# Fourteen idle products ahead of the first transposes in place of eleven, and six more behind them

## What was changed

`keep_clock(8)` and `keep_clock(3)` become `keep_clock(14)`. Between `turn_x(0)` and `project_v(0)` a `keep_clock(6)` is added: six more idle products in the same bank. `project_v(0)` writes that bank (bank_d) too, with its first product starting a new sum.

```diff
-            keep_clock(8)
-            keep_clock(3)
+            keep_clock(14)
             turn_x(0)
+            keep_clock(6)
             project_v(0)
             project_q(0)
             project_k(0)
```

## What the kernel has to compute

```python
x = x + mixer(layernorm(x), ...)          # conv, q/k/v, gates, scan, group norms, output product
x = x + attention(layernorm(x), ctx, ctx) # 32 query heads, 8 key/value heads of width 8
x = x + experts(layernorm(x), ...)        # router, 8 experts (top 2 of 2 groups) and a shared one
```

```python
m = jnp.mean(x, -1, keepdims=True); v = jnp.var(x, -1, keepdims=True)
xn = (x - m) / jnp.sqrt(v + eps)
q = _l2norm((xn @ Wq.T).reshape(...)); k = _l2norm((xn @ Wk.T).reshape(...)); v = (xn @ Wv.T).reshape(...)
```

## Baseline

| | before |
|---|---|
| time, median of 2 runs | 168.06 us (168.03 to 168.08) |
| the profiled execution's own time | 167.94 us |
| its span on the slowest core, core 0 | 166.1 us |
| spans of cores 0 to 7 | 166.1, 160.4, 165.7, 163.4, 160.9, 165.4, 164.2, 166.0 us |
| mean granted PE clock of cores 0 to 7 | 0.774, 0.807, 0.781, 0.787, 0.799, 0.773, 0.788, 0.780 |
| PE busy, core 0 | 155.4 us, 94% of the span |
| VectorE (DVE), ScalarE (ACT), GpSimd (POOL) busy | 111.5, 79.9, 42.7 us |
| PE's share of the chain that ended last | 86% |
| granted PE clock on core 0, 8 to 12, 12 to 16, 16 to 20, 20 to 24 us | 1.00, 0.81, 0.75, 0.61 |
| the same, 24 to 28, 28 to 32, 32 to 36, 36 to 40 us | 0.81, 0.81, 0.56, 0.80 |

### Its profile

One profiled execution on the slowest core, in us unless ns is written; L12 is line 12 of the kernel. 1 busy time (PEld: TensorE's weight loads), 2 busy tenths in 40 slices (PEclk: granted clock), 3 DMA queues, 4 the chain that ended last, 5 costly groups with the idle time before them and its releaser, 6 DMA issues.

```text
span 166.1 us, 2960 instructions; the slowest of 8 cores (160.4 to 166.1 us)
## 1 busy us (share of the span) xinstructions
PE 155.4 (94%) x981; PEld 115.7 (70%) x981; DVE 111.5 (67%) x301; ACT 79.9 (48%) x176; POOL 42.7 (26%) x82
## 2 busy tenths in 40 slices
PE   6799999998989699994999999999999999999992
PEld 2388878986768344553787777666888888888871
DVE  1396759759789796579479896708746576445572
ACT  3348668952492836751625435764123422332440
POOL 5330010000114200004005201840984434644100
PEclk9998668758678755786578888888888888888887
DMA  5899999000000000000000000000000000000001
GB/s 83 254 287 311 337 338 323 32 0 0 0 0 4 0 0 0 0 4 0 2 0 0 4 0 0 2 4 0 0 6 0 0 34 4 32 0 0 4 0 63
DMA packets 3534, 8.83 MB, mean 53 GB/s; under 512 B 544, under 2 KB 1952, under 8 KB 3520
## 3 DMA queue, kind: packets, MB, share of 16 engines
q1 hardware_dynamic: 3520, 8.65, 16.8%
HBM read 8.12 MB, written 0.52 MB: 52 GB/s over the span
## 4 chain that ended last, share of the span: by engine, by line
PE 86%; DVE 6%; DMA 2%; POOL 2%; ACT 1%; issue 1%; SPq 0%; DVEq 0%
PE bank_b L864 14%; PE bank_c L1168 13%; PE bank_a L864 13%; PE bank_b L896 6%; PE bank_a L896 4%; PE bank_b L1085 3%; PE bank_a L1085 3%; PE bank_b L1032 3%; PE bank_c L896 3%; PE bank_a L934 3%; PE bank_d L896 2%; DMA x_in<-in_x 2%; PE bank_d L934 2%; PE bank_c L951 2%; PE bank_d L876 2%; PE bank_c L1062 2%
## 5 line engine op out<-in xcount | busy, mean ns | idle before, releaser
L1168 PE MATMUL bank_c<-wfd_h,work 128*128 128x256 f16 x112 | 22.6, 305 | 0.0
L420 POOL TENSOR_TENSOR work<-work 128x256 f16<-128x256 f32 x23 | 15.8, 690 | 22.6 <-ACT work L688 22.3
L688 ACT ACTIVATE work<-work 128x256 f16<-128x256 f32 x28 | 11.4, 413 | 12.0 <-PE bank_c L1168 9.3
L411 POOL TENSOR_TENSOR work<-work 128x256 f32<-128x256 f32 x17 | 12.3, 733 | 14.7 <-ACT work L671 12.2
L1644 DVE SCALAR_TENSOR_TENSOR work<-work,bank_a 128x256 f32<-128x256 f32 x14 | 5.9, 419 | 13.4 <-ACT work L677 13.3
L1168 PEld LDWEIGHTS bank_c<-wfd_h,work 128*128 128x128 f16 x112 | 11.6, 108 | 3.5 <-issue 1.1
L378 POOL TENSOR_SCALAR rs<-mv 128x1 f32<-128x1 f32 x12 | 2.7, 223 | 41.3 <-DVE mv L1379 41.0
L677 ACT ACTIVATE work<-bank_b 128x256 f32<-128x256 f32 x14 | 5.4, 382 | 15.7 <-PE bank_b L864 15.7
L864 PE MATMUL bank_b<-work,wfu_h 128*128 128x256 f16 x56 | 12.6, 314 | 0.0
L864 PE MATMUL bank_b<-work,wfg_h 128*128 128x256 f16 x56 | 12.6, 314 | 0.0
L677 ACT ACTIVATE work<-bank_a 128x256 f32<-128x256 f32 x14 | 5.3, 382 | 14.9 <-PE bank_a L864 14.9
(11 more groups left out here) (206 smaller groups left out, 387.9 us busy)
## 6 DMA issues: line engine op xcount, KB each, us to landing
stage<-in_wfg SPq DMA_DIRECT2D x2, 896.0 KB, 12.8
stage<-in_wfu SPq DMA_DIRECT2D x2, 896.0 KB, 15.0
stage<-in_wfd SPq DMA_DIRECT2D x2, 896.0 KB, 14.0
wqkv<-in_wqkv SPq DMA_DIRECT2D x3, 256.0 KB, 4.9
x_in<-in_x SPq DMA_DIRECT2D x4, 128.0 KB, 4.3
out_y<-x SPq DMA_DIRECT2D x4, 128.0 KB, 1.7
wgate<-in_wgate SPq DMA_DIRECT2D x1, 272.0 KB, 6.5
ctxs<-in_ctx SPq DMA_DIRECT2D x2, 128.0 KB, 6.6
```

The source lines that it names most:

```text
L411: pool.tensor_tensor(ff_w[k % 2][i], ff_u[k % UPS][i], wx[i], ALU.mult).then_inc(weighted.sem, 1)
L420: pool.tensor_tensor(hid_l[k % 2][i], src, hid_h[k % 2][i], ALU.subtract).then_inc(hid_low.sem, 1)
L688: act.activation(hid_h[k % 2][i], src, ACT.Copy).then_inc(hid_high.sem, 1)
L1168: ins = pe.matmul(bank_c[i][:, t * DM:(t + 1) * DM], h[k % 2][i][:, tile(t)], w[:, k, :], start=first and t == 0, stop=last, skip_group_ch ...
```

## Expected

PE was taken to bound the kernel, hardly resting from 8 us on; a head delay of +0.80 to +1.36 us, less a fifth to a half, left +0.4 to +1.1 us: 168.7 us, range 166.9 to 170.2.

## On the chip

New time over old: 1.006, so slower.

| | before | after |
|---|---|---|
| time, median | 167.99 us (42 runs, 167.07 to 169.19) | 169.07 us (43 runs, 168.54 to 170.28) |
| ratio to before, 95% interval | | 1.006 (1.0042 to 1.0078) |
| profiled execution's own time, its longest span | 167.94, 166.1 us (core 0) | 168.72, 166.9 us (core 2) |
| start of the first projection, mean of 8 cores of the profile | 7.44 us | 8.35 us |
| mean span of a core | 164.50 us (14 runs) | 165.45 us (28 runs) |

The kernel became slower by 0.6%, 1.1 us. The ratio and the means over cores use only runs in which neither die (cores 0 to 3, cores 4 to 7) ran longer than the other at a lower clock. The mean span grew by 0.95 us (95% interval 0.7 to 1.2, from redrawing whole runs). The start of the first projection is known from the one profiled run of each kernel alone.

The account below looks back on a forecast made before the run.

Parts of the forecast that it names:

- Three more idle products ahead, priced at 0.21 us each: Head of PE: an added idle product costs 0.21 us; on core 0 three more end the first stretch at 6.55, not 5.91.
- The case named as an aside: Head of PE: were the three added products still at the low clock, 0.6 us more.
- A start of the first projection 0.80 us later, and 1.36 where the transposes had run in one piece: Before `project_v(0)`: both additions start it 0.80 us later on core 0, 1.36 us on cores with four transposes in one piece.
- the six behind the transposes: Between transposes and first projection: six added products cost 1.28 us less PE's 0.56 us wait for ScalarE's copy.
- A fifth to a half of the delay is taken up later: Between 40 and 60 us, PE's waits for DVE and ScalarE absorb that share, leaving +0.4 to +1.1 us.
- The drop of the clock behind the narrow products is moved among the cores, not removed: Behind the 8-column products: the half-clock drop (eight projection products 3.08 and 2.91 us, not 2.27) only shifts among cores.
- The strongest way to the other side: Broken head activity causes the drop; filled gaps return 0.81 and 0.64 us, about as much near 33 us, less 0.8: 166.0 us.

## Looking back

### Why the prediction held, and where its steps failed

The main cause of the measured +1.1 us (169.07 against 167.99 us, ratio 1.006, 1.0042 to 1.0078) is the longer head of PE, passed on whole to the end at an unchanged clock. In the one trace of each kernel the first projection starts at 8.35 us on the mean of the eight cores, against 7.44 before: +0.90 us. Over many runs the mean span of a core grew from 164.50 to 165.45 us, +0.95 (0.7 to 1.2), while the mean granted clock stayed at 0.784. On two cores with the same low-clock stretches the projection was 1.81 us later and the last product 1.99 us later. And with six idle products more than the change has, the first projection started 2.34 us later than before and the mean core took 2.58 us more.

**Three more idle products ahead, priced at 0.21 us each, 0.6 us more if at the low clock.** Half right. On three cores the fourteen took 4.6 to 4.7 us, as the eleven had (4.2 to 4.9); on the other five, where the faster pace came later, 5.6 to 6.2 us. On core 3 they took 6.06 us against 4.88 for eleven, 1.18 us for three, so there the low price of 0.4 us held. The case named as an aside was the case on five of eight cores. The six behind the transposes took the forecast time: 1.29 us from the first of them to the projection (7.53 to 8.82 us on core 5), 0.215 each. The forecast had read the 0.21 us from the projections as running at twice the pace for their length. As it stands that reading is wrong: eight projection products of 256 columns take 1.73 us from start to start (0.216 each), which per column is the 0.42 us for 512 of the idle ones. The price came out because a projection product (f32) takes as long for 256 columns as an idle one (f16) for 512 at the same clock. The Trainium skill, TensorE: Matmul & The Clock Gate, section "Wait — 56ns, not 53.3ns?", gives 426.7 ns cold and 215.7 ns warm from one product of 512 columns to the next; the trace agrees, with 0.42 us in the eleven of before and 0.215 us in these six.

**A start of the first projection 0.80 us later, and 1.36 where the transposes had run in one piece.** Too long: five of the eight cores had run the transposes in one piece, so the forecast's own mean was 1.15 us, and +0.90 was measured. The term that was mis-sized is the six behind the transposes, put at 1.28 less a wait of 0.56, 0.72 us. On core 5 the time from the start of the transposes to the projection grew from 1.22 us (5.63 to 6.85) to 1.73 us (7.09 to 8.82), 0.51 us: the first of the six starts 0.44 us behind the start of the transposes, while the last of those is still on its way (they are listed with 0.60 us). The spread over the cores is wide: +1.97 us on core 5, only +0.20 on core 2, as two profiled executions also differ in when the pace of the idle products rose.

**A fifth to a half of the delay is taken up later, where PE waits for DVE and ScalarE between 40 and 60 us.** This step failed. Nothing was taken up: on the two cores with the same low-clock stretches, 1.81 us apart at the first projection, the distance is 1.98 us at the output products near 45 us and 2.00 us at those near 78 us. PE's waits there are not slack. What DVE and ScalarE work on at that point was itself computed by PE a moment earlier, so a later head makes them later as well, and the wait keeps its length (0.31 and 0.35 us). The forecast of 168.7 was 0.4 us low for this reason, and would have been lower still had the head delay not been put a quarter of a microsecond too long. The two errors ran against each other, so in part it came so near by luck. The measured +0.90 without a discount gives 168.96 us from the 168.06 that were known then, and the measured median is 169.07.

**The drop of the clock behind the narrow products is moved among the cores, not removed.** Right for this change. On the slowest core eight projection products took 3.52 us directly behind the narrow ones; three of the eight cores show that drop near 18 us against four before, and the mean clock is the same.

**The strongest way to the other side: filled gaps at the head remove the drop, for 166.0 us.** It did not happen with this change. But a path near it exists: with eighteen idle products behind the transposes instead of six, the kernel took 162.92 us against 167.94, ratio 0.971. A filled gap is not needed for it, as a wait of 4 us in the same place, with the first projection at 11.0 us, brought three runs of six to 163.8 to 165.6 us (168.23 before on that chip). The late start is what the two have in common. It is not the whole cause: with three more idle products ahead alone, two neighbouring cores kept a granted clock of 1.00 with first projections at 6.93 and 8.27 us; and with starts at 8.0 us, a wait of 1.20 us left 18 of 48 cores at a mean clock of 0.84 or more, where six idle products left none.

What stays open: three more idle products ahead alone (+1.06 us) and six behind alone (+1.03 us) each measured as much as both together, though their heads grew by only 0.46 and 0.52 us. The slowest of eight cores sets the time, and which low-clock stretches it has varies by run. Their mean cores took no longer than before (164.35 and 164.25 us against 164.50), and cores of equal mean clock +0.2 and +0.4 us, which goes with the heads; but with six runs each this is not settled. Also open is what holds the fall to 0.81 off.

### What to carry to other kernels

If PE sets the pace from its first real product on, anything put before that product is paid at the end in full, as long as the granted clock stays the same. A wait later in the kernel counts as slack only if what it waits for doesn't itself descend from the delayed work. When the cores of one run differ by 6 us through their clocks, compare means over cores and pairs of cores with the same clock, not the slowest core of each trace. And try a large dose beside the small one: six, twelve and eighteen products behind fourteen gave +1.1, +2.8 and -5.0 us (the twelve on another chip), which no straight line through the first two would have shown.

### What the runs showed of the hardware

The granted clock falls from 1.00 to 0.81 at 11.1 to 12.5 us on all cores of the profile before, 4.1 to 5.1 us behind the first projection. It moves with that start: it came at 12.6 to 14.9 us with the change (start 8.35 us on the mean) and at 14.9 to 16.1 us with twelve products (9.78 us). With eighteen idle products behind the transposes and the start at 10.9 us it came at 82 to 84 us on six cores of the profile and not at all on cores 4 and 5 (clock 1.00 from 84 to 100 us on both, spans 148.6 and 150.9 us), and no core of its 8 runs had a mean clock under 0.84; that was worth more than the 3.45 us of later start. With the same late start by a wait, no core had a mean clock under 0.83 in three of six runs, and in the one of them that was profiled the fall came at 84 to 86 us. Some cores escape it with an early start too: in the trace with three more products ahead alone, cores 6 and 7 (starts at 6.93 and 8.27 us) fell only near 80 us. In 18 runs of the kernel before, 6 of 144 cores had a mean clock of 0.93 or more. The Trainium skill, TensorE: Matmul & The Clock Gate, section "Seeing it yourself", names a peak-current limit that takes a whole die to 13/16 of the clock and says that "zeroed inputs run unthrottled". The level agrees, 0.81 here. The whole die does not: in the other three runs with that wait the low clock was that of a pair of cores (0 and 1, or 2 and 3, at 0.77 to 0.79), and the other two cores of the same die had 0.85 to 0.94. Cores 6 and 7 above differ from 4 and 5 of their die in the same way. The idle products are all zeros, so they may well pass under that limit; no run here had idle products of other values. What keeps the clock up (the end of the other load at the head, or the cores' place against each other) wasn't measured.

The clock also falls to half while PE is busy without a gap: behind the sixteen products of 8 columns each, at 15.53 to 17.6 us on core 2 of after, eight projection products took 3.52 us instead of 2.28. The same sixteen products are run on every core, and the fall stands behind them on four of eight cores before, on three after, and on none with eighteen idle products behind the transposes; what decides it isn't shown.

The page gives a granted clock of 1.00 for the first slices, yet idle products of 512 columns take 0.42 us there, the pace of 1.2 GHz, and 0.215 us in the six behind the transposes, under the same printed clock. At the head the durations have to be read, not the clock.
